# A fused attention and feed-forward layer: VectorE's weight-quantisation steps and end-of-step work moved to other units, constant rows written by GpSimd copies

### Which function is being tuned?

```python
# x: (16, 256, 256), 16 heads of 16, latent width 64, feed-forward width 1024
k_eff = (Wdq.T @ Wuq.T @ Wuk).reshape(nh, hs, Lkv)
v_eff = (Wuv.T @ Wo.T).reshape(Lkv, nh, hs).transpose(1, 0, 2)
c_kv = x @ Wdkv.T
q = (x @ Wdq.T @ Wuq.T).reshape(B, T, nh, hs).transpose(0, 2, 1, 3)
q_lat = einsum('bhtd,hdl->bhtl', q, k_eff)
scores = einsum('bhtl,bsl->bhts', q_lat, c_kv) / sqrt(hs)      # causal mask
attn = softmax(scores)
y = einsum('bhtl,hld->bhtd', einsum('bhts,bsl->bhtl', attn, c_kv), v_eff)
x = layernorm(x + y)
w_up, w_dn = mxfp4(up_kernel), mxfp4(down_kernel)   # blocks of 32: power-of-2 scale, 4-bit codes
x = layernorm(x + gelu(x @ w_up + up_bias) @ w_dn + down_bias)
```

### What was edited?

`Q_SLOTS` issues VectorE's quantisation links in later units (links 1 and 2 in units 4 and 5, 3 to 6 in unit 7, 8 and 9 in unit 8, 10 and 11 in unit 9, 13 in unit 10), and link 15 in unit 0 of the next step. GpSimd does both `lo_part` subtractions first, then its three quantisation links, then both residual adds. The second `invert_sum` and `normalise` go into unit 11, ahead of links 1 to 4 of `split_nmax`; the statistics go from unit 5 to unit 6. At step 0 the transposes of the maxima and ScalarE's copy of them are issued in unit 0 and not in unit 1. The constant rows are moved once by two DMAs to `thr_rows`, and GpSimd copies them from there into each of the three buffers, where DMAs wrote them before.

```diff
--- before.py
+++ after.py
@@ -108,7 +108,7 @@
         up_loaded, dn_loaded = sem("up_loaded"), sem("dn_loaded")
         const_made = sem("const_made")
         rows_set = sem("rows_set")
-        thr_made, thr_set = sem("thr_made"), [sem(f"thr_set{t}") for t in range(3)]
+        thr_made, thr_moved, thr_set = sem("thr_made"), sem("thr_moved"), [sem(f"thr_set{t}") for t in range(3)]
         fold_ps = sem("fold_ps")
         fold_sb = sem("fold_sb")
         x_loaded = [sem(f"x_loaded{i}") for i in range(3)]
@@ -132,7 +132,7 @@
 
         Q_STEPS = 17
 
-        Q_SLOTS = ((), (), (1, 2), (3, 4), (5,), (6,), (8,), (9, 10), (11,), (), (13,), ())
+        Q_SLOTS = ((), (), (), (), (1,), (2,), (), (3, 4, 5, 6), (8, 9), (10, 11), (13,), ())
         rstd_chain = sem("rstd_chain")
 
         ln1_mean = tile(top, "ln1_mean", [P, NT], F32)
@@ -180,6 +180,7 @@
 
             thr_q = tile(pa, "thr_q", [NTHR, T], BF16)
             thr_k = tile(pa, "thr_k", [NTHR + 3, T], BF16)
+            thr_rows = tile(pa, "thr_rows", [P, 2, T], BF16)
 
 
 
@@ -345,7 +346,7 @@
 
                         if u == 0:
                             if b.known is not None and b.known < 3:
-                                pe.wait_ge(thr_set[b.m], 2 * 16)
+                                pe.wait_ge(thr_set[b.m], 2)
                             pe.wait_ge(stk_loaded[b.m], (b.round + 1) * (16 * 2 * NPROD))
                         qb, kb, h0, diagonal = unit(u)
                         if not diagonal:
@@ -482,6 +483,8 @@
                             second, has_second, v = ((old, has_old, u + U - LEAD) if u < LEAD else
                                                      (now, has_now, u - LEAD))
                             diagonal = unit(u)[3]
+                            if u == 0 and s == 0:
+                                nmax_transposes(now)
                             if u in (0, 3) and has_old:
                                 values_first(old, u // 3 + 2)
                             if u in (2, 5) and has_old:
@@ -500,7 +503,7 @@
                                 second_scores(second, v)
                             if u == 1 and has_far:
                                 projection(far, wq2, 0, PROJ[1], q_ready, q_rest)
-                            if u == 1 and has_now:
+                            if u == 1 and has_now and s > 0:
                                 nmax_transposes(now)
                             if u == 2 and has_far:
                                 if s == -2:
@@ -658,7 +661,7 @@
                                 exponentials(now, u - LEAD)
                             if u == 1 and has_far:
                                 hi_part(far, PROJ[1], q_ready, qp[0], q_hi)
-                            if u == 1 and has_now:
+                            if u == (0 if i is None and s == 0 else 1) and has_now:
                                 save_nmT(now)
                             if u == 1 and has_old:
                                 slice_out(old.n)
@@ -730,26 +733,28 @@
                                            pattern=[[1, T]], channel_multiplier=-BLK).then_inc(thr_made, 1)
 
                     def thresholds(t):
-                        pool.dma_start(k_stk[t][MROW:ROWS, :, :],
-                                       thr_k[:].unsqueeze(1).to_broadcast([NTHR + 3, H, T])).then_inc(thr_set[t], 16)
-                        pool.dma_start(q_stk[t][MROW:SROW, :, :],
-                                       thr_q[:].unsqueeze(1).to_broadcast([NTHR, H, T])).then_inc(thr_set[t], 16)
+                        pool.wait_ge(thr_moved, 2 * 16)
+                        pool.tensor_copy(k_stk[t][MROW:ROWS, :, :],
+                                         thr_rows[MROW:ROWS, 1:2, :].to_broadcast([NTHR + 3, H, T])).then_inc(thr_set[t], 1)
+                        pool.wait_ge(thr_set[t], 1)
+                        pool.tensor_copy(q_stk[t][MROW:SROW, :, :],
+                                         thr_rows[MROW:SROW, 0:1, :].to_broadcast([NTHR, H, T])).then_inc(thr_set[t], 1)
+                        pool.wait_ge(thr_set[t], 2)
 
                     pool.wait_ge(thr_made, 2)
-                    thresholds(0)
+                    pool.dma_start(thr_rows[MROW:SROW, 0, :], thr_q[:]).then_inc(thr_moved, 16)
+                    pool.dma_start(thr_rows[MROW:ROWS, 1, :], thr_k[:]).then_inc(thr_moved, 16)
                     pool.memset(mask_qk[:], 0.0).then_inc(rows_set, 1)
                     pool.memset(mask_kq[:], 0.0).then_inc(rows_set, 1)
                     pool.wait_ge(rows_set, 6)
                     for t, sign in ((mask_qk, 1), (mask_kq, -1)):
                         pool.affine_select(out=t[:], in_=t[:], compare_op=ALU.is_ge, fill=-3.0e38, base=0,
                                            pattern=[[0, G], [-sign, P]], channel_multiplier=sign).then_inc(rows_set, 1)
+                    pool.wait_ge(rows_set, 8)
+                    thresholds(0)
                     for t in range(3):
                         pool.memset(v_sb[t][:, :, :, D:D + 1], 1.0).then_inc(rows_set, 1)
                         pool.memset(v_sb[t][:, :, :, D + 1:BLK], 0.0).then_inc(rows_set, 1)
-
-                    pool.wait_ge(cc_stacked[0], 2 * 16)
-                    for t in (1, 2):
-                        thresholds(t)
 
                     def live(i, c):
                         return i is not None or 0 <= c < NB
@@ -782,17 +787,16 @@
                         has_old, has_now, has_far = (live(i, s + k) for k in (-1, 0, 2))
                         if has_far:
                             lo_part(far, q_r, qp[1], q_mid, qp[2], q_lo)
+                            lo_part(far, k_r, kp[1], k_mid, kp[2], k_lo)
+                            if i is None and far.n < 2:
+                                pool.wait_ge(k_lo, far.n + 1)
+                                thresholds(far.n + 1)
                         if has_now:
                             quantise(now.n, 7)
-                        if has_far:
-                            lo_part(far, k_r, kp[1], k_mid, kp[2], k_lo)
-                        if has_now:
                             quantise(now.n, 12)
+                            quantise(now.n, 14)
                         if has_old:
                             residual(old, 0)
-                        if has_now:
-                            quantise(now.n, 14)
-                        if has_old:
                             residual(old, 1)
 
                     for s in range(-3, 4):
@@ -929,7 +933,7 @@
                         for u in range(U):
                             if has_nxt:
                                 maxima(nxt, u)
-                            if u == 5 and has_older:
+                            if u == 6 and has_older:
                                 for t in range(TB):
                                     statistics(older, t)
                             if u == 11 and has_nxt:
@@ -946,16 +950,15 @@
                             if u == 9 and has_old:
                                 invert_sum(old, 0)
                                 normalise(old, 0)
+                            if u == 11 and has_old:
+                                invert_sum(old, 1)
+                                normalise(old, 1)
+                            if u == 0 and has_old:
+                                quantise(old.n, 15)
 
                         if has_nxt:
                             for k in range(1, NM_STEPS):
                                 split_nmax(nxt, k)
-                        if has_old:
-                            invert_sum(old, 1)
-                            normalise(old, 1)
-                        if has_now:
-                            quantise(now.n, 15)
-
                     def double(t, loaded):
 
                         dve.wait_ge(loaded, 16)
```

### What does the profiler show before the change?

The page is one execution under the profiler, slowest core; times in us unless marked ns, Lnnn a source line. Parts: engine busy times, 40 slices in busy tenths (PEclk is TensorE's granted clock), DMA queues, the critical chain, the costliest instruction groups (busy, mean ns, idle before and its releaser), DMA issues. The chain is left out here.

```text
span 462.1 us, 13486 instructions
## 1 busy us (share of the span) xinstructions
PE 397.6 (86%) x4917; PEld 313.5 (68%) x4917; DVE 370.7 (80%) x888; ACT 295.6 (64%) x535; POOL 165.2 (36%) x308
## 2 busy tenths in 40 slices
PE   5457969999999988998899999758999999999980
PEld 3344757776776766676676667436999788888870
DVE  3346678999999999999999999578566886786776
ACT  2322657787786777777678676636677666767650
POOL 6410304333432433332333242234007347347451
PEclk9968799999999999999999999887999999999995
DMA  5575584554554554554555350000000100110112
GB/s 132 100 215 153 140 231 128 141 142 120 155 144 126 156 137 127 143 141 117 140 147 155 93 141 26 4 2 0 2 1 0 48 32 16 45 45 0 47 45 92
DMA packets 47015, 44.25 MB, mean 96 GB/s; under 512 B 5379, under 2 KB 46603, under 8 KB 46961
## 3 DMA queue, kind: packets, MB, share of 16 engines
q1 hardware_dynamic: 45424, 42.49, 32.9%
q0 software_dynamic: 288, 0.42, 1.0%
q10 hardware_dynamic: 1248, 0.59, 0.5%
HBM read 11.21 MB, written 4.19 MB: 33 GB/s over the span
## 5 line engine op out<-in xcount | busy, mean ns | idle before, releaser
L588 ACT ACTIVATE p<-bank 128x512 f32<-128x512 f32 x192 | 111.0, 603 | 62.2 <-PE bank L324 62.0
L819 DVE TENSOR_REDUCE nmax<-bank 128x4 f32<-128x512 f32 x192 | 129.0, 680 | 24.0 <-PE bank L324 22.3
L324 PE MATMUL bank<-k_stk,q_stk 103*128 103x128 bf16 x768 | 76.8, 224 | 15.1 <-DMA k_stk<-k_part 12.2
L324 PE MATMUL bank<-q_stk,k_stk 106*128 106x128 bf16 x768 | 75.2, 222 | 4.7 <-DMA q_stk<-nmT 4.7
L1253 DVE TENSOR_TENSOR h_lo<-h_f,h_hi 128x512 fp32r<-128x512 f32 x64 | 53.3, 840 | 20.2 <-ACT h_hi L1150 20.0
L324 PE MATMUL bank<-p,v_sb 128*32 128x256 f32 (+1 forms) x1024 | 69.1, 342 | 0.1
L1142 ACT ACTIVATE h_f<-bank,up_bias 128x512 f32<-128x512 f32 x64 | 44.1, 689 | 38.9 <-PE bank L1105 37.1
L324 PEld LDWEIGHTS bank<-k_stk,q_stk 103*128 103x128 bf16 x768 | 46.2, 99 | 30.8 <-issue 12.8
L1115 PE MATMUL bank<-w_q,h_hi 128*128 128x256 f32 x256 | 66.0, 292 | 1.1 <-DVE h_lo L1253 0.9
L1115 PE MATMUL bank<-w_q,h_lo 128*128 128x256 f32 x256 | 63.8, 280 | 0.0
L324 PEld LDWEIGHTS bank<-q_stk,k_stk 106*128 106x128 bf16 x768 | 51.5, 99 | 7.5 <-DMA q_stk<-nmT 5.5
(11 more groups left out here) (147 smaller groups left out, 713.8 us busy)
## 6 DMA issues: line engine op xcount, KB each, us to landing
q_stk<-q_part SPq DMA_DIRECT2D x96, 128.0 KB, 2.4
k_stk<-k_part SPq DMA_DIRECT2D x93, 128.0 KB, 2.4
x_in<-in_L_attn_x_dram SPq DMA_DIRECT2D x16, 256.0 KB, 3.7
xr<-in_L_attn_x_dram SPq DMA_DIRECT2D x16, 256.0 KB, 3.6
out_dram<-y SPq DMA_DIRECT2D x8, 512.0 KB, 3.0
cc<-cc_low SPq DMA_DIRECT2D x32, 64.0 KB, 2.0
w_raw<-in_L_ffn_up_kernel_dram SPq DMA_DIRECT2D x1, 1024.0 KB, 5.3
w_raw<-n_L_ffn_down_kernel_dram SPq DMA_DIRECT2D x1, 1024.0 KB, 5.6
```

What stands on the lines that cost most here:

```text
L324: return nc.tensor.matmul(o, lhsT, rhs, start=start, stop=stop, **kw)
L588: nc.scalar.activation(dst, PS2[u % 2][:, :].rearrange("p (h q) -> p h q", h=G), ACT.Exp, scale=SCALE).then_inc(exp_done, 1)
L819: nc.vector.tensor_reduce(nmax[:, u % 3, h0:h0 + G], PS1[u % 2][:, :].rearrange("p (h k) -> p h k", h=G), axis=AX_X, op=ALU.max, negate=Tr ...
```

### What were the times without the change?

| | |
|---|---|
| time before, median of 3 runs | 464.47 us (460.07 to 468.27) |
| profiled execution | 463.79 us, span 462.1 us |
| PE busy | 397.6 us (86%) |
| DVE busy | 370.7 us (80%) |
| ACT busy | 295.6 us (64%) |
| POOL busy | 165.2 us (36%) |

### What did the forecast say?

The prediction took VectorE to bound the steady attention steps, with TensorE capping the gain. From 464.5 us it took 12 us for 13 steps and 1 us for the start: 451.5, rounded to 452 us, range 445 to 460.

### What happened to the run time?

Slower: a run takes 3.0% more time than it did.

The changed kernel takes 477.16 us (median of 4 runs, 476.82 to 479.72) against 464.31 us before: the ratio is 1.0295, with a 95% interval of 1.025 to 1.034. It is slower by about 13 us, where 12 us less was forecast.

The account below looks back on a forecast made before the run.

Parts of the forecast that it names:

- VectorE is the bound: Steady attention steps: VectorE, busy 143.65 of 150 us against TensorE's 139.32, was taken to set the 16.5 us step.
- the 1.4 us of stalls: Steady step: two-dimensional SBUF operations of VectorE were said to stall while GpSimd runs, 1.4 us a step in all.
- 0.9 us a step: Gain taken for each steady attention step, with TensorE as cap, over 13 steps: 12 us.
- 0.95 us at L910: VectorE's int32 tensor_scalar, 1.23 us under GpSimd's k_part subtraction against 0.28 for the same shape at L912: about 0.95 us stalled.
- 0.2 at L905: VectorE operation taking 0.37 us under GpSimd's q_part subtraction: about 0.2 us a step stalled.
- The third stall: VectorE's L921, taking 0.55 us under GpSimd's residual add: about 0.25 us a step stalled.
- The stalls themselves: VectorE's slow steps were laid to GpSimd running beside them; with both subtractions run earlier, most was expected to go.
- priced them at 0.4 us: Cost given back: residual adds now falling beside the nm_part casts, perhaps 0.4 us.
- The next maxima start 0.6 us earlier: End of step: moving the yn pair ahead lets the next maxima start 0.6 us earlier, where TensorE idles 1.30 us.
- the 0.7 us by which the yn pair delays the splits: End of step on VectorE: the yn pair moved ahead of the splits was expected to delay them by 0.7 us.
- The copies are hidden: Start: GpSimd's copies, 8.4 us a buffer, end near 16 us for the first buffer, before TensorE needs it at 28.3.
- the early transposes at step 0: Start of the attention half: issuing the nmax transposes earlier at step 0 was expected to give about 1 us.

### Why was the prediction wrong?

**The main cause.** The change made the steady attention step longer, 16.91 us instead of 16.47 (means of eleven steps: 16.96 and 16.50), because it put work ahead of the splits, the small VectorE operations that turn a batch's score maxima into bf16 parts for TensorE to transpose. From the end of the last maxima to the end of the splits VectorE takes 2.03 us instead of 1.09: 0.6 us is the yn pair (the second `invert_sum` and `normalise`), and 0.4 us is a split cast stalled by the residual add which that yn releases on GpSimd. TensorE works through its own list in order and waits there (9.5 us in a stretch of 200 us).

What of this reaches the step can be read by cutting a step in two: from TensorE's key projection to the end of VectorE's last maxima, and from there to the next maxima. What is left, 1.36 to 1.41 us, is nearly the same in all kernels. Links are the 17 operations that quantise a slice of the feed-forward weights, and the link order is the units in which they are issued.

| one steady step, us | to the last maxima | to the next ones | step |
|---|---|---|---|
| the kernel before | 13.11 | 2.00 | 16.47 |
| the changed kernel | 13.47 | 2.03 | 16.91 |
| before, with only the new link order | 13.14 | 2.41 | 16.91 |
| before, with only the yn pair moved | 13.21 | 2.30 | 16.88 |
| new link order, first residual add in its old place | 13.41 | 1.99 | 16.77 |
| changed, yn pair put back | 13.13 | 2.06 | 16.58 |
| changed, yn pair and first residual add put back | 13.49 | 1.63 | 16.51 |

In the changed kernel the first part grew. The split maxima come late to the DMA that carries them to TensorE's operand, and the second scores start 0.33 us later for it; with the pair alone put back this delay is gone, and so is 0.33 us of the step. The second part should have shrunk and did not: link 15, moved out of it, saves about 0.4 us, and the stalled cast takes as much. The twelve steady steps make 5.2 us of the loss of 13.4. With the pair and the first residual add put back, the kernel took 469.5 us; with the yn pair alone moved in the kernel before 472.8 us, and with the link order alone changed 473.9 us. The two do not add up. With the link order alone GpSimd's first residual add stalls the first split cast (0.60 us instead of 0.18); in the changed kernel that add runs beside the yn pair, and the second one stalls another cast.

**"VectorE is the bound": the step that failed.** The prediction took VectorE for the engine that sets the step, so that each stall taken from it would shorten the step. This was read from busy sums over 150 us (143.65 us for VectorE, 139.32 for TensorE), and VectorE had next to no waits for TensorE that would have warned of it. But for some 13 us of each 16.5 us step TensorE too ran without a listed wait, so this stretch took TensorE's own time whatever VectorE did. The forecast counted the 1.4 us of stalls as 0.9 us a step off the path. The two largest shares of them, 0.95 us at L910 and 0.2 at L905, lie in this stretch, and their worth was zero. With only the order of the quantisation links changed, the 1.23 us link fell to 0.29 us, and TensorE reached one operation ahead of this link's place and one behind it 5.93 and 10.00 us after its key projection, 5.94 and 10.01 before; VectorE waited for TensorE instead, 11.7 us in 200 us where it was 0.2. VectorE was on the path only at both ends of this stretch. The third stall, 0.25 us at L921, lay at such an end, and a new wait for yn used up what its going gave.

**The stalls themselves** were read rightly. They come from GpSimd work beside them, and they went away. But the new order made others. The forecast priced them at 0.4 us and set them against the 0.9; the measured stall of 0.4 us had that size, but it lay on the path, where nearly all of the 0.9 us did not.

**"The next maxima start 0.6 us earlier"** was how the forecast paid for the 0.7 us by which the yn pair delays the splits. It did not come: the next maxima start 2.03 us after the last ones end, 2.00 before, and 2.30 with the pair alone moved. TensorE's wait for the maxima all but vanished all the same (14.2 to 1.2 us in 200 us), since TensorE now comes to them later, after its wait for the splits (9.5); waits for yn (3.3) and for the transposed maxima's DMA came on top. For this DMA the second scores wait 0.33 us, as the projection behind it starts 6.26 us into the step instead of 5.94.

**What was not seen at all.** Two links moved to VectorE's unit 9 stand ahead of the first yn, which frees a bank that TensorE's value product waits for: 0.26 us a step. (Where link 13 behind it is no longer stalled, as in the changed kernel, its 0.27 us make this good.) With the link order changed and both residual adds in their old places, this left the step at 16.77 us. And link 15 of the last batch fell behind the 17 links of the layer norm, with ScalarE waiting 2.65 us ahead of the last exponential; with this link issued in its own step, the time from the last splits to the feed-forward half was 20.10 us instead of 22.58.

**"The copies are hidden"** was worked out for the first buffer only, where it held. A VectorE operation ahead of the splits of batch 0 takes 3.36 us under one of the 3.60 us copies for the third buffer. All four kernels with the copies, the changed one and three variants, took 16.46 us from TensorE's first scores to the end of these splits; the kernel before and the three variants with the DMAs took 12.7 to 13.5. The first scores themselves came earlier with the copies (23.7 to 26.8 us against 27.7 to 28.3). The copies were not tried alone, so what they cost on balance stays open. The same holds for the early transposes at step 0, which were forecast to give 1 us: TensorE now waits 5.07 us in its list for the splits that they need.

**The sum, in the traces:** twelve steady steps 5.2 us; the step to the last batch's splits 2.8; from there to the feed-forward half 2.9; the start and the first steps 2.4. In the step to the last splits the clock had its part too: TensorE waited longer for the splits at its two ends (1.51 us and 2.19 us, where it was 0.44 and 0.75), and behind the first of these waits its granted clock fell as low as 0.50, the lower of its two levels (1.2 of 2.4 GHz), and was under 1.00 for some 4 us, where the kernel before kept 1.00. The 2.4 us of the start are less sure, as in executions of the same code this part moved by 3 us.

### What carries over to other kernels?

Before pricing a stall on the busiest engine, look for the stretch in which the other engine of the pair runs without waits: in this kernel a stall there was free, and only what lay in the gaps counted. When work is reordered in fixed lists, ask of each moved piece who waits for what now stands behind it, and at which engine its release starts something that can block the next piece. Check the first and the last round of a loop by themselves, since work that is hidden for the first buffer can lie under something else for the next, and a link moved into "the next step" then meets the epilogue.

### What did the runs show of the hardware?

A 128x16 tensor_tensor of VectorE, 0.17 us by itself, took 3.36 us when a GpSimd copy of 7x4096 bf16 (3.60 us) had started 0.26 us before it, and ended with it:

```profile
38.94 3.36 DVE L831 TENSOR_TENSOR nmax<-nmax 128x16 f32<-128x16 f32 x1
...
38.68 3.60 POOL L740 COPY q_stk<-thr_rows 7x4096 bf16<-7x4096 bf16 x1
```

So GpSimd work on seven partitions held up a VectorE instruction on 128 for as long as the GpSimd one lasted. The other three kernels with these copies show the same, 3.28 to 3.32 us. Two reads of the granted clock in the same stretch of program, kernel before and changed kernel (two rows of each, the clock is the third number from the end):

```profile
284.00:286.00 2.00, 2.00 (x44) 1.38 (x39) 1.83 (x6) 1.20 (x3) 0.17 (x1) 1.00 0.00 0
286.00:288.00 2.00, 2.00 (x45) 1.71 (x38) 1.97 (x6) 1.12 (x3) 0.87 (x2) 1.00 0.00 0
```

```profile
284.00:286.00 2.00, 1.77 (x30) 1.15 (x34) 2.00 (x5) 1.19 (x3) 0.00 (x0) 0.79 0.00 0
286.00:288.00 2.00, 2.00 (x25) 1.32 (x25) 0.50 (x2) 0.61 (x2) 0.00 (x0) 0.50 0.60 138
```

At the lower level a group of eight value matmuls took 1.08 us in place of 0.64; this one fall cost about 1.5 us between two points of TensorE's list (3.88 us instead of 2.35), more than three times what the change cost in a steady step.
